# Last layer of an eight-core transformer stack: output projection per sweep, own features picked out after the transposition, routing weights by Tanh, and a cross-attention whose layer norm and softmax sum are folded into neighbouring operations

## The chip, the cores and the metric

One Trainium2 chip, eight cores, one program. Each core computes its own 128 of the 1024 output rows (two sequences of 512 tokens, four cores to a sequence) and talks to no other. The metric is the time of one execution on the device in microseconds, that of the slowest core. TensorE (PE) does matrix products and transpositions, VectorE (DVE) and ScalarE (ACT) element-wise work, GpSimd (POOL) the powers and rotary products, and SyncE (SP) issues the transfers.

## What is computed

The reference is a stack of four pairs of attention and feed-forward on x of 2x512x128. The change lies in the third pair's last transformer layer (of four) and the fourth pair:

```python
# third pair, feed-forward: four decoder layers on h = layernorm(x)
for l in range(4):
    h = clip(h + attention(rms(h, ln1[l]), wq[l], wk[l], wv[l], wo[l]), -100, 100)   # 16 heads of 64, 4 key/value heads, causal
    h = clip(h + moe(rms(h, ln2[l]), wr[l], wg[l], wu[l], wd[l]), -100, 100)         # 8 experts, 2 used, width 256
x = x + h
# fourth pair
n = layernorm(x)
scores = where(mask == 0, -1e10, (n @ ctx.T) * 0.25)         # 77 context rows
x = x + softmax(scores) / (1 - DROP) @ ctx
n = layernorm(x)
mult1, mult2, idx = sparse_mixer_top2(n @ gate_w.T, 0.01)    # softmax over the logits that are within 2% of the best
x = x + sum over e of w_e * (silu(n @ w1[e].T) * (n @ w3[e].T)) @ w2[e].T            # 8 experts, width 512
```

## The kernel before

Every core holds its whole sequence (four tiles of 128 tokens) through layers 0 to 2, since keys and values need all tokens; from the last layer's queries on it computes only its own tile, which is slot `OWN` of `x`, `y` and `xn` and the columns `own_cols` of `xnT`. `own_is` is 1 for the core's own tile and 0 for the others.

**Order of the work.** `transformer_steps` gives each step of the early stages and the four layers a hand-written slot number, and the sorted list `STEPS` is walked by every engine: each runs the steps that it has a branch for, in that order, and waits on semaphores. So a step's slot decides what it stands behind in each engine's queue. What follows the last layer's routing is written out after the loop, engine by engine.

**Attention.** A sweep is one key/value group g of one query tile; its `rows` products give row maxima (`row_max`), its blocks of 128 keys give scores, `probs_block` (Exp) and `values`; `normalise` divides, `turn_out` transposes into a bank of PSUM, and ACT's `out` copies it to `oT2` (shown as `big`). In the last layer there are four sweeps of four blocks. `output_projection` then multiplies all eight 128-row parts of `oT2` with `wo_sb` (16 matmul records for one tile, as each float32 product is two passes).

**Norm and routing.** `normed` is square, power (POOL), scale, transposition (`features`), `tokens` (ACT, times `ln_w`, and a rounded copy `x_high`), `tokens_low` (DVE). For the own tile the last layer first picks the core's tile out of `y` (`select_own`, four operations), then does a second `normed` for it. `choose` and `choice_weights` turn logits into the weights of the two chosen experts with one Exp on ACT; experts use Silu. Exp and Silu are in different tables of ACT, hence the ACT_TABLE_LOAD records. In layers 1 and 2 the first half's routing lies between two experts of the other half.

**Spare banks.** `take_spare` hands out banks 4 and 7 in turn over the list of their users; each user waits until the reader of the user two before it is done.

**Experts' weights.** `stream` has eight slots of 384 KB for the layers' experts, `stream3` four slots of 768 KB for the fourth pair's; its experts 4 to 7 wait for the slot of experts 0 to 3:

```python
                elif e >= 4:
                    sp.wait_ge(own_down, NE + e - 3)
                sp.dma_start(stream3[:, e % 4, :], a["expert3_w"][e]).then_inc(ld_mw3[e % 4], 16)
```

**Own experts.** `own_experts` on PE runs up(0), up(1), down(0), up(2), down(1) and so on; ACT applies Silu to an `up`, DVE multiplies (`hmo`), and a `down` needs that product. DVE adds the results with their weights in `acc_own`. In the fourth pair all of DVE's routing stands before its first `hmo`, and ACT's Exp of the routing before its first Silu.

## Time and profile before

| what | value |
|---|---|
| time, 3 runs | 833.39, 833.7, 834.9 us, median 833.7 us |
| the profiled execution | 834.16 us; its slowest core (5) spans 832.4 us |
| spans of cores 0 to 7 | 824.9, 827.4, 830.4, 831.6, 824.5, 832.4, 831.6, 824.9 us |
| busy, core 5 | PE 687.4 us (83%), DVE 526.4 (63%), ACT 351.3 (42%), POOL 273.3 (33%) |
| chain that ended last | PE 60%, DVE 18%, issue 9%, POOL 6%, ACT 5%, DMA 1% |
| granted clock of TensorE, core 5 | mean 0.881 of full speed |

The 1.8 us between span and time are the launch and the end of the program, which no core's span holds. The share of busy time is a mean over stages: in the middle layers PE is busy nearly all the time, while in the first 300 us and behind 768 us it waits for other engines by turns. The granted clock is 1.00 (2.4 GHz) or 0.50 (1.2 GHz) at any moment; a value between is a stretch that holds both.

### The profile page before, as it was taken

How to read it: one execution, taken by the hardware profiler on the slowest of the kernel's cores; microseconds unless marked ns; L12 is line 12 of the kernel's file. 1: busy time of each engine (PE TensorE's matmuls, PEld its weight loads, DVE VectorE, ACT ScalarE, POOL GpSimd, SP SyncE). 2: the span in 40 equal slices, each digit the busy share in tenths (PEclk: the TensorE clock that was granted, in tenths of full speed). 3: DMA queues.
4: the chain of work that ended last, by engine and by line, in shares of the span. 5: the costliest groups of instructions: out<-in, count | busy, mean ns of one | idle time of the engine just before them, and what ended most of it. 6: DMA issues, size and time to landing. Idle time of an engine off the chain costs nothing.

```text
span 832.4 us, 13608 instructions; the slowest of 8 cores (824.5 to 832.4 us)
## 1 busy us (share of the span) xinstructions
PE 687.4 (83%) x4675; PEld 615.8 (74%) x4675; DVE 526.4 (63%) x1445; ACT 351.3 (42%) x743; POOL 273.3 (33%) x388
## 2 busy tenths in 40 slices
PE   4978597266769789899999889999979989589858
PEld 2867475145758778798999779899978879367747
DVE  4453856773686596766578885675987645662453
ACT  2312354121445465555455564444555523353221
POOL 6222632111464055455202653450145320441000
PEclk9967599557789899799999897999999999689869
DMA  7200000002050000000041000001300003500004
GB/s 213 66 1 1 0 2 0 1 0 83 1 174 4 1 23 13 12 1 2 27 133 32 23 12 1 1 26 58 97 22 12 13 26 96 208 1 1 2 0 156
DMA packets 13277, 32.15 MB, mean 39 GB/s; under 512 B 2917, under 2 KB 6143, under 8 KB 13082
## 3 DMA queue, kind: packets, MB, share of 16 engines
q1 hardware_dynamic: 13210, 31.28, 11.9%
q8 instruction: 39, 0.64, 0.3%
q14 instruction: 28, 0.23, 0.1%
HBM read 31.21 MB, written 0.07 MB: 38 GB/s over the span
## 4 chain that ended last, share of the span: by engine, by line
PE 60%; DVE 18%; issue 9%; POOL 6%; ACT 5%; DMA 1%; SPq 0%; POOLq 0%; DVEq 0%; ACTq 0%
PE psum L1369 10%; PE psum L1034 4%; PE psum L1427 4%; PE psum L1035 3%; PE psum L1036 3%; PE psum L1387 3%; PE psum L1312 3%; PE psum L1347 3%; PE psum L1340 3%; DVE q_parts L2170 2%; DVE negmax L2182 2%; PE psum L1453 2%; PE psum L1111 2%; POOL rot_cos L985 2%; POOL rot_sin L984 2%
## 5 line engine op out<-in xcount | busy, mean ns | idle before, releaser
L1369 PEld LDWEIGHTS psum<-v_ones,probs_block 128*128 128x128 f32 x1088 | 148.8, 201 | 11.7 <-issue 0.8
L1369 PE MATMUL psum<-v_ones,probs_block 128*128 128x65 f32 x1088 | 143.0, 278 | 0.0
L1691 ACT ACTIVATE probs_block<-psum 128x512 f32<-128x512 f32 x136 | 81.1, 599 | 108.1 <-PE psum L1347 106.7
L2182 DVE TENSOR_REDUCE negmax<-psum 128x2 f32<-128x1024 f32 (+3 forms) x104 | 88.0, 849 | 33.4 <-PE psum L1322 12.6
L997 POOL TENSOR_TENSOR q_shift<-ident,negmax 64x256 fp32r<-64x256 f32 x104 | 67.7, 651 | 112.7 <-issue 57.1
L984 POOL TENSOR_TENSOR rot_sin<-rot_sin,rope 128x256 f32<-128x256 f32 x80 | 61.1, 764 | 98.0 <-DVE rot_sin L2155 96.9
L1312 PE MATMUL psum<-k_high,q_parts 128*128 128x512 f32 (+3 forms) x208 | 59.4, 369 | 12.5 <-DVE negmax L2182 7.8
L2170 DVE TENSOR_TENSOR q_parts<-rot_cos,q_parts 64x256 fp32r<-64x256 f32 (+1 forms) x112 | 60.0, 536 | 13.2 <-ACT q_parts L1683 11.2
L985 POOL TENSOR_TENSOR rot_cos<-rot_cos,rot_sin 128x256 f32<-128x256 f32 (+1 forms) x88 | 64.4, 732 | 6.9
L1340 PE MATMUL psum<-q_parts,k_high 128*128 128x512 f32 x136 | 63.8, 469 | 2.9 <-DVE y L2227 2.9
L1347 PE MATMUL psum<-q_shift,k_low 128*128 128x512 f32 x136 | 59.9, 440 | 4.7 <-POOL q_shift L997 4.7
L1682 ACT CAST q_shift<-rot_cos 64x256 fp32r<-64x256 f32 (+1 forms) x112 | 43.7, 390 | 39.8 <-POOL rot_cos L985 38.4
L1034 PE MATMUL psum<-x_high,w_high 128*128 128x256 f32 x192 | 58.5, 305 | 0.6 <-issue 0.6
L977 POOL TENSOR_TENSOR rstd<-var_eps,half_power 128x2 f32<-128x2 f32 (+1 forms) x16 | 11.1, 691 | 142.9 <-DVE var_eps L2060 142.9
L1035 PE MATMUL psum<-x_high,w_low 128*128 128x256 f32 x192 | 54.9, 286 | 0.0
L1036 PE MATMUL psum<-x_low,w_high 128*128 128x256 f32 x192 | 54.7, 285 | 0.0
L1427 PE MATMUL psum<-stream,hmo 128*128 128x128 f32 x384 | 51.8, 278 | 1.6 <-DVE hmo L2218 1.6
L2154 DVE TENSOR_TENSOR rot_cos<-psum,rope 128x256 f32<-128x256 f32 x80 | 33.5, 419 | 26.3 <-PE psum L1036 25.6
L1793 ACT ACTIVATE sil<-psum 128x512 f32<-128x512 f32 x48 | 28.7, 598 | 47.5 <-PE psum L1036 45.3
L1427 PEld LDWEIGHTS psum<-stream,hmo 128*128 128x128 f32 x384 | 46.7, 191 | 2.7 <-DVE hmo L2218 2.6
L1312 PEld LDWEIGHTS psum<-k_high,q_parts 128*128 128x128 f32 x208 | 34.0, 204 | 17.3 <-issue 9.9
L2218 DVE TENSOR_TENSOR hmo<-psum,sil 128x512 f32<-128x512 f32 x48 | 32.9, 686 | 20.6 <-ACT sil L1793 18.1
(367 smaller groups left out, 1632.2 us busy)
## 6 DMA issues: line engine op xcount, KB each, us to landing
stream<-in_expert_w SPq DMA_DIRECT2D x32, 384.0 KB, 3.2
stream<-in_expert_w SPq DMA_DIRECT2D x8, 768.0 KB, 5.9
aw<-in_attn_w SPq DMA_DIRECT2D x16, 224.0 KB, 2.5
wo_sb<-in_wo SPq DMA_DIRECT2D x4, 512.0 KB, 3.6
rope<-in_rope SPq DMA_DIRECT2D x1, 1024.0 KB, 5.3
nv_space<-in_nvw SPq DMA_DIRECT2D x1, 768.0 KB, 11.2
work<-in_l1wq SPq DMA_DIRECT2D x1, 512.0 KB
work<-in_l1wk SPq DMA_DIRECT2D x1, 512.0 KB
```

Of the source, the lines that this page charges most:

```text
L984: link(pool.tensor_tensor(to_s, to_s, angle, ALU.mult))
L985: pool.tensor_tensor(to_c, to_c, to_s, ALU.add).then_inc(rope_done, 1)
L1034: pe.matmul(to, w[0], x_high[:, cols], start=True, stop=False)
L1035: pe.matmul(to, w[1], x_high[:, cols], start=False, stop=False)
L1036: return pe.matmul(to, w[0], x_low[:, cols], start=False, stop=True)
L1312: pe.matmul(to, q_parts[:, g, 2 * pair + e, query_cols_in_half(l, qt)], k_high[:, g, 0:n], start=e == 0 or not pair_in_bank(i), stop=False)
L1340: pe.matmul(to, k_high[:, g, tok(kb)], q, start=True, stop=False)
L1347: pe.matmul(to, k_low[:, g, tok(kb)], q_shift[:, g, :, query_cols_in_half(l, qt)], start=False, stop=True).then_inc(block_full, 1)
L1369: mm = pe.matmul(bank[5 + i % 2][:, h * VC:(h + 1) * VC], probs_block[:, b % PBUFS, tok(h)], v_ones[:, g, kb, :], start=first and h == 0, ...
L1427: mm = pe.matmul(bank[output_bank(l, h, e, n)][:, tok(t)], hmo[:, n % 2, c * HS + t * P:c * HS + (t + 1) * P], stream[:, e, 2 * FF2 + c * ...
L1691: nc.scalar.activation(probs_block[:, b % PBUFS, :], bank[2 + b % SBUFS], ACT.Exp).then_inc(block_exp, 1)
L2182: nc.vector.tensor_reduce(negmax[:, i % 3, 2 * pair:2 * pair + 2], scores, AX.X, ALU.max, negate=True).then_inc(max_done, 1)
```

## The change

1. The last layer's output projection is cut into one piece per sweep (`own_wo`), two of the eight parts each, into columns 384 to 511 of the bank that the sweep's transposed output stands in; DVE adds each piece to `y` (`own_add`). The step `wo` of the last layer goes.
2. The own tile is picked out of the transposed features `xnT` (`own_first`, `own_second`), so its own square, power, scale and transposition go; `select` on `y` stays, later.
3. Routing weights of two experts are 0.5 + 0.5 tanh and 0.5 - 0.5 tanh in place of Exp and a reciprocal; in the fourth pair Exp(g) becomes (1 + t)/(1 - t) with t = tanh(g/2).
4. The fourth pair's keys are centred and scaled once, early (`context_sums3` on PE, `context3` on DVE). x itself is transposed, and the scores are multiplied by 1/std; Exp subtracts the maximum by its bias and gives the sum; the division comes with the addition to x, behind the product.
5. The fourth pair's routing uses wider operations; its first Silu and `hmo` stand before the weights' last operations; tables are loaded ahead by small activations on a dummy.
6. Experts 4 to 7 of the fourth pair go to slots of `stream` that the layer-3 experts have left. Accumulations start from y or x and end in x.

```diff
+            if SWEEPS[i][0] == LAST:
+                at(last + 1.9, "own_wo", i)
+                at(last + 2.2, "own_add", i)
...
+    us(41, "context_sums3")
+    us(42, "context3")
...
-    at(start + 1.06, "select", LAST)
-    normed(start + 1.79, LAST, 0, OWN_HALF)
+    at(start - 3, "own_first")
+    at(start + 2.18, "own_second")
+    at(start + 2.38, "own_high")
+    at(start + 2.53, "own_low")
+    at(start + 4.73, "select", LAST)
...
-    output(end + 0.99, LAST, OWN_HALF)
+    normed(end + 2.84, LAST, 1, OWN_HALF)
...
+        def expert3(e):
+            if e < 4:
+                return stream3[:, e, :]
+            return stream[:, 2 * (e - 4):2 * (e - 4) + 2, :].rearrange("p a n -> p (a n)")
...
-                    sp.wait_ge(own_down, NE + e - 3)
-                sp.dma_start(stream3[:, e % 4, :], a["expert3_w"][e]).then_inc(ld_mw3[e % 4], 16)
-            sp.wait_ge(x_final, 3)
+                    sp.wait_ge(own_down, 2 * (e - 4) + 2)
+                sp.dma_start(expert3(e), a["expert3_w"][e]).then_inc(ld_mw3[e] if e < 4 else ld_mw[2 * (e - 4)], 16)
+            sp.wait_ge(own_acc, 2 * NE)
...
+            def own_projection(i):
+                _, g, _ = SWEEPS[i]
+                pe.wait_ge(ld_wo, LAST * 16 + 16)
+                pe.wait_ge(oT2_ready, number("out", i))
+                for j in (2 * g, 2 * g + 1):
+                    mm = pe.matmul(bank[5 + i % 2][:, OWN_WO], oT2[:, j, 0:P], wo_sb[:, j, :], start=j == 2 * g, stop=j == 2 * g + 1)
+                mm.then_inc(own_projected, 1)
...
+                elif part == "context_sums3":
+                    to = take_spare("context_sums3", (), SC)
+                    pe.wait_ge(consts_pool, 3)
+                    pe.wait_ge(ld_c, 32)
+                    pe.matmul(to, ones[:, :], ctxT[:, :], start=True, stop=True).then_inc(mean_full, 1)
...
+            pe.wait_ge(x_final, 1)
+            pe.transpose(bank[7][:, 0:P], x[:, OWN, :], ident[:, :]).then_inc(own_tp, 1)
             pe.wait_ge(own_xT, 1)
-            pe.matmul(bank[0][:, 0:SC], xnT[:, own_cols], ctxT[:, :], start=True, stop=True).then_inc(products3, 1)
-            pe.wait_ge(shifts3, NORMED3)
+            pe.matmul(bank[0][:, 0:SC], xnT[:, own_cols], ctx3T[:, :], start=True, stop=True).then_inc(products3, 1)
+            pe.wait_ge(probs_exp3, EXP3)
...
-                    nc.scalar.activation(rt[:, 1, 0:nt], rt[:, 0, 0:nt], ACT.Exp).then_inc(top_exp, 1)
+                    nc.scalar.activation(rt[:, 1, 0:nt], rt[:, 0, 0:nt], ACT.Tanh, scale=-0.5).then_inc(top_exp, 1)
...
+            def own_features_chosen(h):
+                mine = xnT[:, own_cols]
+                dve.wait_ge(rms_xT, number("tokens", LAST, 0, h))
+                for i in half_tiles(h):
...
+                        ins = nc.vector.scalar_tensor_tensor(mine, xnT[:, tok(i)], own_is[:, i:i + 1], mine, ALU.mult, ALU.add)
...
+            own_stats()
...
+            link(nc.vector.scalar_tensor_tensor(probs3[:, :], bank[0][:, 0:SC], rstd[:, OWN:OWN + 1], fill3[:, :], ALU.mult, ALU.add))
+            nc.vector.tensor_reduce(max3[:, :], probs3[:, :], AX.X, ALU.max, negate=True).then_inc(shifts3, 1)
...
+            nc.vector.scalar_tensor_tensor(x[:, OWN, :], bank[5][:, 0:P], rec3[:, :], x[:, OWN, :], ALU.mult,
+                                           ALU.add).then_inc(x_final, 1)
```

**What stands where now.** In the rows below L numbers are lines of the kernel that the rows are of; brackets name semaphores waited for; `big` is `oT2`.

PE at the end of the last layer's first sweep, before: the transposition of the sweep's output (`ident,attn_out`), then the next sweep's block.

```order
L1369 MATMUL psum<-v_ones,probs_block 128x65 x3
L1377 MATMUL psum<-ident,attn_out 128x128 [waits out_normed]
L1377 MATMUL psum<-ident,attn_out 128x128
L1340 MATMUL psum<-q_parts,k_high 128x512 [waits block_exp]
L1342 MATMUL psum<-own_blocks,ident_bf 128x512
L1347 MATMUL psum<-q_shift,k_low 128x512 [waits shift_ready]
```

The same place of the changed kernel:

```order
L1395 MATMUL psum<-v_ones,probs_block 128x65 x3
L1403 MATMUL psum<-ident,attn_out 128x128 [waits out_normed]
L1403 MATMUL psum<-ident,attn_out 128x128
L1412 MATMUL psum<-wo_sb,big 128x128 [waits outT_ready,ld_wo]
L1412 MATMUL psum<-wo_sb,big 128x128
L1364 MATMUL psum<-q_parts,k_high 128x512 [waits block_exp]
```

The sweep's piece of the projection stands directly behind the transposition whose copy by ACT it waits for; this is so after each of the first three sweeps, and after the fourth it stands where the eight products of `wo` stood.

PE at about 78 us, before, behind the last query product of the second pair's first half (`x_low,l1wq_high`):

```order
L1036 MATMUL psum<-x_low,l1wq_high 128x256
L1128 MATMUL psum<-bias_row,one_row 128x128 [waits ld_biases,q2_out]
L1128 MATMUL psum<-bias_row,one_row 128x128
L1145 MATMUL psum<-w2T,outs 128x128 [waits ternary_done,relu_done]
L1145 MATMUL psum<-w2T,outs 128x128 x7
L1196 MATMUL psum<-keyB,work 128x154 [waits ctx_max,prepared_out,q2_out]
```

and in the changed kernel:

```order
L1057 MATMUL psum<-x_low,l1wq_high 128x256
L1523 MATMUL psum<-ctxT,ones 128x77 [waits ld_ctx,consts_pool,q2_out]
L1149 MATMUL psum<-bias_row,one_row 128x128 [waits ld_biases,q2_out]
L1149 MATMUL psum<-bias_row,one_row 128x128
L1166 MATMUL psum<-w2T,outs 128x128 [waits ternary_done,relu_done]
L1166 MATMUL psum<-w2T,outs 128x128 x7
```

The new product has taken the spare bank that `stage_out` (`bias_row`) had, so that `stage_out` takes the other one and waits for one more copy of the queries.

ACT from the last layer's routing (`rt`) to the end, before:

```order
L1787 ACTIVATE rt<-rt 128x1 [waits top_gap]
L1705 ACT_TABLE_LOAD
L1705 ACTIVATE sil<-psum 128x256 [waits own_up] x2
L1705 ACTIVATE sil<-psum 128x256 [waits own_h,own_up] x6
L1798 COPY xnT<-psum 128x128 [waits own_tp]
L1802 ACT_TABLE_LOAD
L1802 ACTIVATE probs<-probs 128x77 [waits shifts3]
L1804 COPY probs3T<-psum 77x128 [waits products3]
L1798 COPY xnT<-psum 128x128 [waits own_tp]
L1807 ACTIVATE hot<-hot 128x2x8 [waits shifts3]
L1705 ACT_TABLE_LOAD [waits own_h]
L1705 ACTIVATE sil<-psum 128x512 [waits own_up]
```

and in the changed kernel from the load behind the layer's eight Silus:

```order
L1842 ACT_TABLE_LOAD
L1842 ACTIVATE table<-half_power 128x1 [waits consts_pool]
L1846 COPY xnT<-psum 128x128 [waits own_tp]
L1850 ACTIVATE probs,sum<-probs,max 128x77 [waits shifts3]
L1852 COPY probs3T<-psum 77x128 [waits products3]
L1853 ACT_TABLE_LOAD
L1853 ACTIVATE table<-half_power 128x1
L1846 COPY xnT<-psum 128x128 [waits own_tp]
L1747 ACTIVATE sil<-psum 128x512 [waits own_h,own_up]
L1857 ACTIVATE hot<-hot 128x2x8 [waits shifts3]
L1747 ACTIVATE sil<-psum 128x512 [waits own_h,own_up] x7
```

Both later loads stand ahead of a copy that waits for PE, and the first Silu ahead of the routing's activation (`hot`). In all ACT has 14 table loads where it had 18: the two pairs around the routing in layers 1 and 2 are gone, one load each side of it.

## Rows read from the trace of the kernel before

All rows are of core 5, the slowest.

**Rows 1.** Stretches: us, busy us and records per engine, PEclk, DMA share, GB/s.
```profile
740.00:760.00 20.00, 19.58 (x128) 15.25 (x126) 11.58 (x23) 9.64 (x24) 6.09 (x11) 1.00 0.00 1
...
770.10:773.80 3.70, 3.62 (x16) 3.44 (x16) 0.03 (x1) 0.00 (x0) 0.00 (x0) 0.55 0.02 4
...
779.00:781.00 2.00, 2.00 (x15) 2.00 (x14) 1.06 (x5) 1.13 (x3) 0.00 (x0) 0.68 0.00 0
...
806.00:808.00 2.00, 2.00 (x13) 2.00 (x13) 1.41 (x9) 0.88 (x2) 0.00 (x0) 0.60 0.00 0
```

**Rows 2.** Timeline at 78 us: start, us, engine, line, operation.
```profile
77.92 0.84 ACT L1593 ACTIVATE work<-psum,l1bqk 128x256 f32<-128x256 f32 x2
78.04 0.71 PE L1128 MATMUL psum<-bias_row,one_row 1*128 1x128 f32 x4
```

**Rows 3.** Timeline behind the routing of layer 1's first half.
```profile
430.36 0.69 DVE L2218 TENSOR_TENSOR hmo<-psum,sil 128x512 f32<-128x512 f32 x1 [0.27 <-ACT sil L1793]
...
431.10 1.16 PE L1427 MATMUL psum<-stream,hmo 128*128 128x128 f32 x8 [0.33 <-DVE hmo L2218]
```

**Rows 4.** Timeline from the last layer's first norm to its first rows.
```profile
712.59 1.13 DVE L2095 SCALAR_TENSOR_TENSOR y<-y,own_is 128x128 f32<-128x128 f32 x3
713.20 0.48 ACT L1635 ACTIVATE xnT<-psum,ln_w 128x256 f32<-128x256 f32 x1 [5.79 <-PE psum L1270]
...
715.10 0.42 DVE L2127 TENSOR_TENSOR x_low<-xnT,x_high 128x256 fp32r<-128x256 f32 x1
...
722.35 2.01 DVE L2170 TENSOR_TENSOR q_parts<-rot_cos,q_parts 64x128 fp32r<-64x128 f32 x4 [0.56 <-ACT q_parts L1683]
...
724.72 1.05 PE L1312 MATMUL psum<-k_high,q_parts 128*128 128x512 f32 x2
```

**Rows 5.** Timeline at the end of the last layer's first sweep.
```profile
749.88 0.48 PE L1340 MATMUL psum<-q_parts,k_high 128*128 128x512 f32 x1
750.16 0.38 ACT L1697 COPY big<-psum 128x256 f32<-128x256 f32 x1 [0.46 <-PE psum L1377]
```

**Rows 6.** The chain that ended last, from 770 us: start, us, what.
```profile
770.11 3.63 PE psum L1387 x16
...
777.32 3.36 PE psum L1453 x16
...
791.48 0.30 DVE x L2390
...
793.32 0.36 DVE xn L2386
793.72 0.34 PE psum L1547
...
795.23 0.25 DVE probs L2397
...
796.35 0.28 ACT probs L1802
...
797.43 0.51 PE psum L1554
...
799.12 0.30 DVE x L2407
...
807.33 1.28 ACT L1705
...
810.10 1.16 PE psum L1441 x8
...
830.09 0.29 DVE x L2435
```

**Rows 7.** Timeline of the fourth pair's experts, first products and last ones.
```profile
802.64 6.17 PE L1453 MATMUL psum<-xnT,stream 128*128 128x128 f32 x32
...
824.97 2.05 PE L1453 MATMUL psum<-xnT,stream 128*128 128x128 f32 x16 [0.31 <-DMA stream<-in_expert_w]
```

**Rows 8.** One line's instructions: ns, min/median/max; an activation with a pointer bias.
```profile
L1585 ACT ACTIVATE outs<-psum,b1c x8: 468/472/479, 54.7 to 73.2; 128x256 f32<-128x256 f32 x8
```

More of the change, by code:

```diff
@@ L416 @@
 BY_NUMBER = {(part, n): key for (part, key), n in NUMBER.items()}
-READER = {"ln_features": "x_low", "maxima": "maxima_out", "context_turn": "context_features", "stage_out": "add",
+READER = {"ln_features": "x_low", "context_sums3": "context3", "maxima": "maxima_out", "context_turn": "context_features", "stage_out": "add",
           "ternary_up": "relu", "query2": "query2_out", "values2": "values2_out", "input3": "input3_out",
@@ L1363, in block_values @@
                     pe.wait_ge(oT2_ready, number("out", i - 2))
+                if first and l == LAST and g >= 2:
+                    pe.wait_ge(own_added, number("own_add", i - 2))
                 if first and experts_before(i, 2):
@@ L1698, in out_features, with own_silu_of @@
                                bank[5 + i % 2][:, 0:2 * P].rearrange("p (j n) -> p j n", j=2)).then_inc(oT2_ready, 1)
-            def own_silus(base, n):
-                for k in range(base, base + NE):
-                    act.wait_ge(own_up, k + 1)
-                    if k >= 2:
-                        act.wait_ge(own_h, k - 1)
-                    nc.scalar.activation(sil[:, k % 2, 0:n], bank[k % 2][:, 0:n], ACT.Silu).then_inc(own_silu, 1)
+            def own_silu_of(k, n):
+                act.wait_ge(own_up, k + 1)
+                if k >= 2:
+                    act.wait_ge(own_h, k - 1)
+                nc.scalar.activation(sil[:, k % 2, 0:n], bank[k % 2][:, 0:n], ACT.Silu).then_inc(own_silu, 1)
             act.wait_ge(consts_pool, 1)
@@ L1771, in _ @@
                     tokens_out(*key)
+                elif part == "own_high":
+                    act.wait_ge(own_chosen, 1)
+                    nc.scalar.copy(x_high[:, own_cols], xnT[:, own_cols]).then_inc(own_rounded, 1)
                 elif part == "aw_high":
@@ L1793, in _ @@
                     nc.scalar.activation(sil[:, n % 2, :], bank[gate_bank(n)], ACT.Silu).then_inc(silu2, 1)
-            own_silus(0, FF2)
+            for k in range(NE):
+                own_silu_of(k, FF2)
+            act.wait_ge(consts_pool, 1)
+            nc.scalar.activation(table[:, :], half_power[:, 0:1], ACT.Exp)
             def own_features_out(k):
@@ L1800, in _ @@
             own_features_out(1)
-            act.wait_ge(shifts3, SHIFTED3)
-            nc.scalar.activation(probs3[:, :], probs3[:, :], ACT.Exp).then_inc(probs_exp3, 1)
+            act.wait_ge(shifts3, MAX3)
+            nc.scalar.activation(probs3[:, :], probs3[:, :], ACT.Exp, bias=max3[:, :], accum_out=sum3[:, :]).then_inc(probs_exp3, 1)
             act.wait_ge(products3, TURNED3)
             nc.scalar.copy(probs3T[:, :], bank[3][0:SC, 0:P]).then_inc(probs_exp3, 1)
+            nc.scalar.activation(table[:, :], half_power[:, 0:1], ACT.Silu)
             own_features_out(2)
+            own_silu_of(NE, FF3)
             act.wait_ge(shifts3, GAP3)
-            nc.scalar.activation(hot[:, 0:2, 0:1, :], hot[:, 0:2, 0:1, :], ACT.Exp).then_inc(probs_exp3, 1)
-            own_silus(NE, FF3)
+            nc.scalar.activation(hot[:, 0:2, 0:1, :], hot[:, 0:2, 0:1, :], ACT.Tanh, scale=0.5).then_inc(probs_exp3, 1)
+            for k in range(NE + 1, 2 * NE):
+                own_silu_of(k, FF3)
         @block.vector
@@ L2248, in own_experts @@
                                             ALU.mult).then_inc(own_h, 1)
+                    if k == base and after_first is not None:
+                        after_first()
                     if k > base:
```

159 lines of the change are left out of this document (96 added, 63 removed).

## The prediction, made before the changed kernel ran

> **What bounds the kernel now.** I read the stretches first. In the last layer's attention PE has work for 19.58 of 20 us at the full clock [rows 1], so there a product added is time added, and so is a pause. Before and behind that stretch no engine is full. The timelines of those places show engines taking turns, and the chain that ended last passes through them: from 770 us it goes from the projection's 16 records through DVE, ACT and PE one at a time [rows 6]. So an edit in the tail is worth the hand-overs that it takes out, and one in the attention what PE issues. The sum is made against the profiled execution, 834.16 us, which is 0.46 us above the median of the three runs.
>
> **Early product for the keys.** At 78 us PE ends the query products and starts `stage_out` at 78.04, while ACT is still copying the last two query tiles until 78.76 [rows 2]. The new product takes the bank that `stage_out` had; `stage_out` now needs the other one, whose reader is that last copy. It starts at about 78.8: +0.8 us, and the product itself fits into the pause. DVE's four small operations stand where it waits for `stage_out`. The scores behind need the same copy and follow in PE's order, so nothing hides it: +0.8 us (0 if a later wait has slack, 0.8 at most).
>
> **Tanh.** In layers 1 and 2 a load of 1.28 us (its length at 807.33 [rows 6]) behind the first half's routing delays a Silu; the `hmo` behind it waits 0.27 us, and PE's down product 0.33 [rows 3]. With the table kept, `hmo` follows DVE's own work at once: 0.27 us twice, -0.5 us. The rest of the 5.1 us of four loads (4 x 1.28) lies beside PE's products. The routing's DVE work is one short operation less and is hidden by the same products. The Trainium skill (ScalarE: Activation LUTs, What ACT_TABLE_LOAD costs) prices each switch of set at about 2.66 us with its drain; the trace has the same 1.28 us load. By that price the four would give 10.6 us, and the sum would be near 818 us.
>
> **Own features from the transposed ones.** Before, the features are in SBUF at 713.68 (713.20 + 0.48), but DVE is at the selection of y and the second norm, and x_low of the half starts only at 715.10 [rows 4]. Now two selections of 0.38 each (1.13 / 3) follow at 713.72, and x_low starts at about 714.5: 0.6 us earlier. The own tile's x_low follows at once instead of behind another transposition. That would bring the own queries some 3 us forward, but their rotary products queue on POOL behind the keys', and the selection of y now takes 1.4 us of DVE (0.28 + 1.13) directly ahead of the `q_parts` that the rows need (at 722.35 before, rows at 724.72 [rows 4]). Going through POOL, ACT and DVE in their orders I get `q_parts` from 721.4 and the rows at 723.3: -1.4 us (between -0.6, the earlier x_low alone, and -2.5, if the selection finds a gap).
>
> **Projection per sweep.** In the attention PE goes from a sweep's transposition straight to the next block. ACT's copy of the transposed output starts at 750.16 and takes 0.38 [rows 5]. The piece of the projection stands directly behind the transposition, so PE waits until 750.54 plus a hand-over of 0.05. Before, the next block was issued at 749.88 and streamed in when the transposition was through, just ahead of ACT's start: a pause of 0.45. Then four matmul records: eight of this size take 1.16 us with their start at the full clock (at 810.10 [rows 6]), so 0.58. Together 1.0 us, three times, in a stage with nothing to spare: +3.0 us (1.5 if the pause is filled by work already in flight, 3.6 if the start costs more). Behind PE's wait stand the next scores; ACT's Exp and DVE's maxima only move with them. What this buys is at the end: 16 records took 3.63 us [rows 6], at a mean clock of 0.55 [rows 1]. Four now start where these did, before most of the fall: 0.7 us (0.58 at the full clock, 0.91 at a quarter of 3.63). -2.9 us.
>
> **Clock.** Of the projection's 3.63 us between attention and experts 0.7 stay, so PE is quieter there and the experts of layer 3 may come up from 1.2 to 2.4 GHz later. Before, they started at 777.32 [rows 6] and the full clock was back at about 780.3 (0.68 in 779 to 781); in the fourth pair, after a long quiet stretch, they started at 802.64 and it was back at 807.6 (0.60 in 806 to 808) [rows 1, 7]. If the first start becomes like the second, 2 us more at half speed cost 1 us. I take +0.4 (0 to 1.0).
>
> **Fourth pair, attention.** Before, x is ready at 791.78 and the attention's result is added from 799.12 on: 7.34 us [rows 6]. Now two paths start from x: stats and POOL as before, ready for DVE at 793.32, and x itself through the same transposition, copy and product that took from 793.72 to 795.23, so 1.51 us, ready at 793.33. They end together. Scale-and-fill and maximum are two of the four operations that took 1.12 (795.23 to 796.35): 0.56, at 793.89. Exp took 0.28; a pointer bias adds 0.1 (0.472 against the copy's 0.38 [rows 8, 5]), and the sum's read-out is not in the trace on ACT: between nothing and a second pass of 0.28, I take 0.1. PE transposes at 794.4, and from there to the addition 1.69 us stay (797.43 to 799.12): 796.1. -3.0, and 0.1 back for the wider addition: -2.9 us. The sum's reciprocal lies beside the transposition, the loads beside the norm (1.28 against 1.5 and more). Without that cover a load would cost its 1.28.
>
> **Fourth pair, experts.** PE starts its first two ups at 802.64 and is through at 808.81, then waits for `hmo` until 810.10 [rows 7, 6], because the load at 807.33 and the Silu stand behind the whole routing. Between 802.64 and that load lie 22 small operations of DVE and one of ACT, some 0.2 each; eight of them go, so that the routing's last difference comes near 805.6. The first Silu now needs only up(0) and no load, and `hmo` ends near 807.5. PE goes on at 808.8: -1.3 us. The weights' last nine operations (1.9 us) end near 809.4, before the second `hmo` can start. The transfers of experts 4 to 7 start while layer 3's experts run, before 791, over 30 us ahead of the product that waits 0.31 for one [rows 7]: -0.3. The two additions that are folded away cost 0.3 each (0.29 at 830.09 [rows 6]): -0.6.
>
> **Sum.** +0.8 - 0.5 - 1.4 + 3.0 - 2.9 + 0.4 - 2.9 - 1.3 - 0.3 - 0.6 = -5.7 us: 828.5 us for the profiled execution, 828.0 us against the median.
>
> **Rivals.** *The pieces of the projection hide* (a gain more). ACT's copy is short and PE has products in flight; if the pause vanishes and the four records cost only their issue, the attention loses 1.5 and not 3.0, and with -2.5 at the rows the sum is -8.3: 825.4 us. Against it: the order puts nothing between transposition and piece. 0.17.
>
> *Each table load is worth its whole length* (the price of ScalarE's queue). If ACT's lateness in layers 1 and 2 carried on through the following experts, the four loads would give 5.1 instead of 0.5, the sum -10.3: 823.4 us. Against it: PE waits 0.33 once per layer and no more [rows 3]. It is the rule of the Trainium skill named above. 0.04.
>
> *The gain is half eaten*: clock and orders of the first 700 us shift by the early 0.8 us, the own queries gain nothing, and the pieces cost 1.2 each: -5.7 + 1.4 + 0.6 + 0.6 = -3.1, 830.6 us. 0.10.
>
> *The clock falls in the attention* (slower). It is at 1.00 from 740 to 760 [rows 1], and at 0.55 just after PE's pause at its end. If a pause at each of the three sweep ends brought on stretches at half speed, every 2 us of such a stretch cost 1. It would take 11.4 us at half speed to cancel the sum and 14.8 to be seen as slower; with 16 of the attention's us it is 836.0 us. The Trainium skill (TensorE: Matmul & The Clock Gate, Part 1) says that the throttled clock is the default and activity releases it; by this rule pauses speak against the change. Against it: the pauses are 0.45 us in stretches otherwise full. 0.06.
>
> *The change doesn't do what it says*: the saved hand-overs in the tail find another late partner, above all the read-out of Exp or POOL's power, and what the attention pays stays: the tail's -2.9 and -1.3 shrink to a third (+2.8), the pieces cost 1.2 each (+0.6), the clock 1.0 (+0.6): -1.7, 832.0 us, just within 0.2% of the median. 0.05.
>
> The forecast itself has 0.58, with its own range 826.5 to 829.7 from the bounds above, which partly cancel.
>
> **How the numbers follow.** 0.2% of 833.7 us is 1.7 us, about what this measurement can tell from no change. Faster: 0.58 + 0.17 + 0.04 + 0.10 = 0.89; same 0.05; slower 0.06. The range leaves out the last two and the table rival (0.15), and reaches from 1 us below the first rival (its bounds add up to that) to the third: 824.4 to 831.0 us.
>
> **What would show it.** `stage_out` with `bias_row` at about 78.8. No load around the routing in layers 1 and 2, and 14 loads. From the last layer's features (`xnT`, 713.20) to its first rows (724.72) 10.1 us instead of 11.5 [rows 4]. From those rows to the (last) piece of the projection 48.4 instead of 45.4 (770.11), with a PE wait for ACT's copy of 0.4 to 0.5 three times. From there to the layer's first expert product (777.32) 4.3 instead of 7.2 [rows 6]. x ready to attention added 4.4 instead of 7.3. No wait for `hmo` over 0.3 at the first down product, and none for the transfer. I am wrong if the clock of the attention stage leaves 1.00, if ACT's copies lie behind an Exp so that PE's pause grows to 1 us, or if the changed phase of the first 700 us moves the cores by more than these few us.

## The result and the profile after

The changed kernel takes 827.1 us against 833.55, a ratio of 0.9915 (95% interval 0.9894 to 0.9936): 6 to 7 us less. The forecast was 828.0. (One of its four launches, 863 us with one die at a lower clock, is left out of the ratio.) The time is right; of the terms behind it two are not, and they cancel, which is luck. The table shows it. It follows the profiled launch through stages marked by PE's instructions, as the median over the eight cores.

| from, to (us) | before | after | forecast |
|---|---|---|---|
| start to `stage_out` with `bias_row` | 76.8 | 77.5 | +0.8 |
| to the end of layer 2's second half of experts (clock time) | 704.5 | 703.2 | +0.3 |
| the same on the slowest core | 709.4 (core 5) | 704.5 (core 3) | +0.3 |
| from there to the last layer's first rows | 15.4 | 14.1 | -1.4 |
| to the last values product | 43.9 | 48.4 | +3.0 |
| to the first own expert product | 8.6 | 6.6 | -2.5 (with the clock's 0.4) |
| to the transposition (x after, xn before) | 16.7 | 14.8 | |
| to the product for the routing | 8.45 | 7.5 | -3.2 with the row above |
| to the end of the last down product | 27.6 | 25.5 | -1.9 |

From the end of layer 2's experts the median core gains 3.6 us where the terms gave 6.0. The slowest core was 4.9 us earlier at that point already, where the terms gave it 0.3 later. So the missing part lies in the attention, and a gain that I had not seen lies in layers 1 and 2.

The head of the page and the stretches of core 3, the slowest after, which answer to [rows 1]:

```profile
span 823.4 us, 13604 instructions; the slowest of 8 cores (819.5 to 823.4 us)
```
```profile
740.00:760.00 20.00, 18.89 (x121) 14.51 (x120) 8.57 (x17) 7.71 (x18) 3.91 (x7) 1.00 0.00 1
...
770.00:774.00 4.00, 1.22 (x5) 0.88 (x5) 1.60 (x8) 0.67 (x2) 0.56 (x1) 0.54 0.00 0
774.00:778.00 4.00, 4.00 (x23) 4.00 (x24) 2.30 (x15) 2.25 (x4) 0.00 (x0) 0.61 0.00 0
778.00:782.00 4.00, 4.00 (x38) 4.00 (x37) 1.96 (x7) 1.15 (x3) 0.00 (x0) 1.00 0.37 71
```

In the attention PE now has work for 18.89 of 20 us, before for 19.58; the clock stays at 1.00 from 740 to 760 us, so the slower rival did not come. Timeline at 77 us, against [rows 2]: `stage_out` waits for the queries' last copy.

```profile
75.96 0.36 PE L1523 MATMUL psum<-ctxT,ones 128*128 128x77 f32 x2
77.05 0.71 PE L1149 MATMUL psum<-bias_row,one_row 1*128 1x128 f32 x4 [0.73 <-ACT work L1636]
```

From the last layer's features to its rows, against [rows 4]: `xnT`, the own columns selected from it, y's selection, the queries' parts, the rows. From 708.06 to 718.46 there are 10.4 us; before there were 11.5, forecast were 10.1. The three operations of y's selection take 2.04 us at their new place; before they took 1.13.

```profile
708.06 0.47 ACT L1678 ACTIVATE xnT<-psum,ln_w 128x256 f32<-128x256 f32 x1 [5.54 <-PE psum L1291]
...
708.57 0.74 DVE L2166 SCALAR_TENSOR_TENSOR xnT<-xnT,own_is 128x128 f32<-128x128 f32 x2 [1.10 <-ACT xnT L1678]
...
715.09 2.04 DVE L2155 SCALAR_TENSOR_TENSOR y<-y,own_is 128x128 f32<-128x128 f32 x3
...
717.15 1.20 DVE L2245 TENSOR_TENSOR q_parts<-rot_cos,q_parts 64x128 fp32r<-64x128 f32 x4
...
718.46 1.19 PE L1336 MATMUL psum<-k_high,q_parts 128*128 128x512 f32 x2 [0.22 <-DVE q_parts L2245]
```

The end of a sweep, against [rows 5]. The transposition starts at 745.00, the next block at 746.38.

```profile
745.00 0.39 PE L1403 MATMUL psum<-ident,attn_out 128*128 128x128 f32 x2
745.43 0.37 ACT L1740 COPY big<-psum 128x256 f32<-128x256 f32 x1 [0.46 <-PE psum L1403]
745.94 0.68 PE L1412 MATMUL psum<-wo_sb,big 128*128 128x128 f32 x4 [0.55 <-ACT big L1740]
746.38 0.48 PE L1364 MATMUL psum<-q_parts,k_high 128*128 128x512 f32 x1
```

The fourth pair's attention, against [rows 6]: the two paths that start from x meet at L2483.

```profile
787.83 0.29 DVE L2477 TENSOR_TENSOR x<-x,y 128x128 f32<-128x128 f32 x1
...
788.86 0.45 PE L1591 MATMUL psum<-ctx3T,xnT 128*128 128x77 f32 x2 [0.35 <-ACT xnT L1846]
789.07 0.58 POOL L1031 TENSOR_TENSOR rstd<-var_eps,half_power 128x1 f32<-128x1 f32 x1
789.75 0.30 DVE L2483 SCALAR_TENSOR_TENSOR probs<-psum,rstd,fill 128x77 f32<-128x77 f32 x1 [1.08 <-POOL rstd L1031]
...
790.35 0.36 ACT L1850 ACTIVATE probs<-probs,max 128x77 f32<-128x77 f32 x1 [1.54 <-DVE max L2484]
790.61 0.19 ACT L1850 ACTIVATION_READ_ACCUMULATOR probs<-probs,max 128x1 f32 x1
...
790.85 0.50 PE L1593 MATMUL psum<-ident,probs 128*77 128x128 f32 x1 [1.54 <-ACT probs L1850]
...
792.60 0.35 DVE L2489 SCALAR_TENSOR_TENSOR x<-psum,rec,x 128x128 f32<-128x128 f32 x1 [1.42 <-PE psum L1595]
```

From x ready (788.12) to the attention's addition (792.60) there are 4.48 us; forecast 4.4, before 7.34. POOL's power ends at 789.65, so the normalisation's path is the later of the two by 0.34 us (the scores are through at 789.31).

The fourth pair's experts, against [rows 7]: PE's first down product follows its ups without a wait, the last expert's products have no wait for a transfer, and one addition is left.

```profile
796.24 6.09 PE L1488 MATMUL psum<-xnT,stream 128*128 128x128 f32 x32
...
800.77 0.69 DVE L2319 TENSOR_TENSOR hmo<-psum,sil 128x512 f32<-128x512 f32 x1 [1.57 <-ACT sil L1747]
...
802.17 1.06 PE L1476 MATMUL psum<-stream,hmo 128*128 128x128 f32 x8
...
816.46 1.95 PE L1488 MATMUL psum<-xnT,stream 128*128 128x128 f32 x16
```

### The profile page after: what moved, and what is told of

Read it like the earlier page. It is cut to its first block, busy times and chain, and to the rows that moved or that the text cites. A ratio compares the mean times of both kernels' runs of the same rounds, so it can differ in the third digit from the quotient of the medians.

```text
span 823.4 us, 13604 instructions; the slowest of 8 cores (819.5 to 823.4 us)
## 1 busy us (share of the span) xinstructions
PE 682.3 (83%) x4676; PEld 610.7 (74%) x4676; DVE 523.8 (64%) x1432; ACT 345.7 (42%) x741; POOL 273.3 (33%) x387
## 4 chain that ended last, share of the span: by engine, by line
PE 62%; DVE 19%; issue 8%; POOL 6%; ACT 4%; DMA 1%; SPq 0%; POOLq 0%; DVEq 0%; ACTq 0%
PE psum L1395 9%; PE psum L1462 5%; PE psum L1055 4%; PE psum L1056 4%; PE psum L1057 4%; PE psum L1488 3%; PE psum L1336 3%; DVE q_parts L2245 3%; PE psum L1422 3%; DVE negmax L2257 3%; PE psum L1371 3%; PE psum L1364 2%; PE psum L1132 2%; POOL rot_cos L1006 2%; POOL rot_sin L1005 2%
## 5 line engine op out<-in xcount | busy, mean ns | idle before, releaser
L1395 PEld LDWEIGHTS psum<-v_ones,probs_block 128*128 128x128 f32 x1088 | 144.9, 196 | 11.3 <-issue 0.8
L1395 PE MATMUL psum<-v_ones,probs_block 128*128 128x65 f32 x1088 | 139.5, 273 | 0.0
L2257 DVE TENSOR_REDUCE negmax<-psum 128x2 f32<-128x1024 f32 (+3 forms) x104 | 87.9, 849 | 32.9 <-PE psum L1346 11.9
L2245 DVE TENSOR_TENSOR q_parts<-rot_cos,q_parts 64x256 fp32r<-64x256 f32 (+1 forms) x112 | 59.1, 528 | 13.6 <-ACT q_parts L1726 11.6
```

The source lines that it names most:

```text
L1395: mm = pe.matmul(bank[5 + i % 2][:, h * VC:(h + 1) * VC], probs_block[:, b % PBUFS, tok(h)], v_ones[:, g, kb, :], start=first and h == 0, ...
L2245: ins = nc.vector.tensor_tensor(head[other], rotary(rot_c, slot, l, h, j)[mine], head[mine].bitcast(F32), ALU.subtract)
L2257: nc.vector.tensor_reduce(negmax[:, i % 3, 2 * pair:2 * pair + 2], scores, AX.X, ALU.max, negate=True).then_inc(max_done, 1)
```

## The experiments

All are compared with the kernel before on their own chip. The edits are made to the changed kernel unless the text says otherwise. For stages the text gives medians over eight cores of the profiled launch, as in the table above.

### Each piece of the projection later

```diff
-                at(last + 1.9, "own_wo", i)
-                at(last + 2.2, "own_add", i)
+                at(last + 2.55, "own_wo", i)
+                at(last + 2.85, "own_add", i)
```

> The changed kernel with each piece of the projection (and its addition to y) moved behind the next sweep's first block and the values products that follow it; nothing else moves. Theory A (the place costs): in the changed kernel PE goes from the transposition (745.00) to the next block in 1.38 us instead of 0.14, because the piece stands directly behind ACT's copy. Moved, only the four matmul records stay, about 0.3 us each time: three times 0.9, about 2.7 us less than the changed kernel, the last layer's attention (rows to last values) 45.7 instead of 48.4 us. Theory B (the clock): the attention is longer because the full clock comes back 2.7 us later behind its first rows (13.9 instead of 11.2 us); then the move gives under 1 us and the stage stays above 47.5. Theory C: the pieces lie in a stage bound by DVE or ACT, the move gives nothing.

Measured: ratio 0.9896 (0.9881 to 0.9912), 824.6 us; the interval overlaps the changed kernel's, the stage is clear. Rows to last values: 45.5 us, 2.9 less than in the changed kernel, and theory A said 45.7. The next block now starts 0.14 us behind the transposition, and the piece stands between products that are ready (its timeline on core 3):

```profile
745.01 0.39 PE L1403 MATMUL psum<-ident,attn_out 128*128 128x128 f32 x2
745.15 0.48 PE L1364 MATMUL psum<-q_parts,k_high 128*128 128x512 f32 x1
...
745.93 1.00 PE L1395 MATMUL psum<-v_ones,probs_block 128*128 128x65 f32 x8
746.77 0.66 PE L1412 MATMUL psum<-wo_sb,big 128*128 128x128 f32 x4
747.19 0.47 PE L1364 MATMUL psum<-q_parts,k_high 128*128 128x512 f32 x1
```

Theory B falls as the main cause. A remnant of it is seen: five cores have 45.5 and three 46.6 us. On core 0 the clock row is back at full 12.1 us behind the first rows, on core 1 14.3 us behind them, and 2.2 us more at half clock are the 1.1 us of difference. The changed kernel has the same two groups, four cores each: 47.9 us where the clock is back 12.0 us behind the rows, 48.9 us where it is 14.2 us. So its median of 48.4 lies between them, and core for like core the place of the piece costs 2.4 us, three times the 0.80 us by which the next thing PE does starts later behind the transposition (0.94 instead of 0.14); the remaining 0.5 us is the clock's later return.

### The whole projection at the end

```diff
-            if SWEEPS[i][0] == LAST:
-                at(last + 1.9, "own_wo", i)
-                at(last + 2.2, "own_add", i)
...
-    normed(end + 2.84, LAST, 1, OWN_HALF)
+    output(end + 0.99, LAST, OWN_HALF)
```

> The changed kernel with the whole projection behind the last sweep again (16 records and one addition), all other edits kept. Theory A: the attention gives back 3.7 us (three times 1.24) or all of its 4.5, and the way from the last values to layer 3's first own expert product is 2.5 to 3 us longer: the kernel is 1 us faster than the changed one, within 0.2% of it. Theory B (the clock lengthened the attention, not the pieces): the attention stays above 47 us and the kernel is 2 us or more slower than the changed one.

Measured: ratio 0.9889 (0.987 to 0.9907), 824.0 us. The attention takes 44.1 us, the way from its last values to the first own expert product 8.5 instead of 6.6. So the projection per sweep, where the change put it, costs 4.3 us and gives back 1.9. That is 2.4 us by the stages and 3 us by the medians of the launches, whose intervals overlap. The 16 records take 3.45 us at a clock that falls within them, four take 0.68:

```profile
762.43 0.44 PE L1398 MATMUL psum<-ident,attn_out 128*128 128x128 f32 x2 [0.73 <-DVE attn_out L2263]
763.42 3.45 PE L1417 MATMUL psum<-wo_sb,big 128*128 128x128 f32 x16 [0.55 <-ACT big L1735]
```

Against the kernel with late pieces (45.5 + 6.4 = 51.9 against 44.1 + 8.5 = 52.6 us) the intervals don't tell which is better. Records moved into a full stretch cost 1.4 us there and give back 2.1 us at the end.

### The routing weights by Exp again

```diff
-                    nc.scalar.activation(rt[:, 1, 0:nt], rt[:, 0, 0:nt], ACT.Tanh, scale=-0.5).then_inc(top_exp, 1)
+                    nc.scalar.activation(rt[:, 1, 0:nt], rt[:, 0, 0:nt], ACT.Exp).then_inc(top_exp, 1)
...
-                nc.vector.tensor_scalar(rt[:, 2, 0:nt], rt[:, 1, 0:nt], 0.5, 0.5, ALU.mult, ALU.add)
-                link(nc.vector.tensor_scalar(rt[:, 3, 0:nt], rt[:, 1, 0:nt], -0.5, 0.5, ALU.mult, ALU.add))
+                link(nc.vector.tensor_scalar(rt[:, 2, 0:nt], rt[:, 1, 0:nt], 1.0, None, ALU.add))
+                link(nc.vector.reciprocal(rt[:, 2, 0:nt], rt[:, 2, 0:nt]))
+                link(nc.vector.tensor_tensor(rt[:, 3, 0:nt], rt[:, 2, 0:nt], rt[:, 1, 0:nt], ALU.mult))
```

> The changed kernel with the routing weights of layers 0 to 2 by Exp, addition, reciprocal and product again, so that the four loads between Exp and Silu in layers 1 and 2 come back; the last routing keeps Tanh. Theory A: 0.5 us slower (two waits of 0.27 us, four loads of 1.28 us beside PE's products otherwise). Theory B (the loads gave the 1.5 us by which the way from the first 77 us to the end of layer 2's experts got shorter): 1.5 us slower on the median core. Theory C (each load worth its length): 5 us slower.

Measured: ratio 0.995 (0.9929 to 0.9972), 830.6 us, so 3.5 us slower than the changed kernel. None of the three theories had this number. It is a mixture: three of its eight launches take 826.6 to 826.9 us, as the changed kernel does, and five take 830.6 to 832.3. Each of the five has a core whose mean granted clock is 0.876 or 0.877; the three have none. The end of layer 2's experts shows where: 705.8 us at the median, but from 702.0 to 708.9 over the cores. The clock in stretches of five us between 440 and 700 us tells the cores apart. In the kernel before, every one of the eight cores has a stretch below 1.00 either in 460 to 470 (three cores) or in 605 to 625 us (five); here six of eight have it; in the changed kernel and in the two experiments above none of 24.

The fall is not the same for all. Elsewhere every one of these kernels is at half clock for a while too, at about 495 us (three cores of the 24: 525) and at 680 to 690. Where the clock falls at 460 in this kernel and the one before, the stretch at 495 lasts 13.7 instead of 6.8 us and another of 3.4 us comes at 533. Summed between 440 and 700 us, the three cores of the kernel before that fall at 460 spend 27.2 us at half clock, its other five 17.0 to 20.4, and the cores of the changed kernel 6.8 to 13.6. The core that ends last here (7, 708.9 us) is the one that falls at 460.

### The product for the keys earlier

```diff
-    us(41, "context_sums3")
-    us(42, "context3")
+    us(31, "context_sums3")
+    us(33, "context3")
```

> The changed kernel with the product for the keys moved 16 us forward, behind the context's values, where the bank that the next stage takes has long been read; its four DVE operations move with it into a wait of DVE. Theory A (the price is the bank): stage_out with bias_row at 77 us starts 0.7 us after the queries' copy no longer but right behind the query products, and every later stage is 0.7 us earlier, less 0.3 for the product in PE's full stretch there: 0.4 us faster than the changed kernel on each core. Theory B (a later wait has slack): no change in the median core's span.

Measured: ratio 0.9917 (0.9903 to 0.9931), 825.9 us. `stage_out` starts without the wait for ACT (on core 3 at 76.56, one hand-over behind the last query product at 76.35), the median core reaches it at 76.6 instead of 77.5 us, and the end of its last down product is at 819.2 instead of 820.1. That is 0.9 us in these two profiled launches, more than theory A's 0.4; the ratios of the two kernels don't differ measurably. Over all the profiled launches the median core reaches `stage_out` at 77.0 to 77.7 us in the six kernels with the product where the change put it, at 76.5 to 76.7 in the three with the product earlier, and at 75.9 to 76.8 in the three with the order before, so single launches leave the price between 0.3 and 1.2 us.

### Tanh alone

The edit is the first experiment with Exp turned round, made to the kernel before.

> The kernel before with one edit, the routing weights of layers 0 to 2 by Tanh. Theory A (the clock): with Exp every core of the kernel before shows a stretch at half clock at 460 to 470 or at 605 to 620 us, 4 to 5 us long on the clock row, with Tanh none of 32 profiled cores of four kernels does. Then these stretches go, the slowest core is at 826 to 828 us less its margin of today, the whole 828 to 830 us. Theory B (the two waits alone): 0.5 us faster, 832.9 us, and the stretches stay. Theory C (other edits of the change removed the stretches): no change.

Measured: ratio 0.9948 (0.9927 to 0.9968), 830.3 us against 834.7 on this chip. This one edit gives 4.4 us; the forecast had 0.5. None of its eight cores has a stretch below 1.00 at either place, and between 440 and 700 us each of them spends 10.2 us at half clock. Over all launches in comparison the slowest core goes from 832.8 to 828.4 us and the median core from 827.7 to 824.5. Theory A holds; the time is just above its 828 to 830. One core of the profiled launch has a late end (below, with the transfers).

The rows, stretches of core 5 of the kernel before and of core 3 of the changed one. Columns are those of [rows 1]; the clock is the third number from the end.

```profile
460.00:465.00 5.00, 3.17 (x13) 2.17 (x14) 4.11 (x14) 2.38 (x6) 4.23 (x6) 0.78 0.16 46
465.00:470.00 5.00, 5.00 (x21) 4.57 (x20) 3.98 (x11) 3.67 (x10) 2.22 (x3) 0.53 0.02 3
...
505.00:510.00 5.00, 5.00 (x21) 4.51 (x21) 1.68 (x7) 1.20 (x3) 3.30 (x5) 0.50 0.00 2
```
```profile
460.00:465.00 5.00, 2.97 (x16) 2.21 (x17) 4.12 (x15) 2.85 (x7) 4.09 (x6) 1.00 0.15 46
465.00:470.00 5.00, 4.48 (x34) 4.07 (x32) 4.68 (x14) 3.65 (x9) 2.46 (x3) 1.00 0.02 5
...
505.00:510.00 5.00, 5.00 (x36) 4.57 (x36) 3.44 (x9) 3.50 (x9) 4.03 (x6) 1.00 0.00 0
```

PE is as quiet in both in 460 to 465 us (3.17 and 2.97 of 5), where the first sweeps of a half start. Before, 2.4 GHz turned into 1.2 there, and from 465 to 470 us PE got through 21 records instead of 34. From 505 to 510 us the core before is still at half clock, the core after is not.

### Whole projection at the end and the product earlier, together

Both edits above, in one kernel.

> The changed kernel with both moves that gave something: the whole projection behind the last sweep, and the product for the keys 16 us forward. Theory A (both prices are independent): 0.7 to 0.9 us below the kernel with the whole projection alone, about 823.1 us, the way from the last layer's first rows to the end unchanged. Theory B (starting phase of the clock decides between such small shifts): within 0.5 us of it, with single cores 1 us off either way.

Measured: ratio 0.9882 (0.9852 to 0.9911), 823.3 us, theory A's number; it lies only 0.6 us from the kernel with the whole projection alone, so the two theories aren't told apart.

### y's own rows selected later

This edit is made to the kernel of the experiment before.

```diff
-    at(start + 4.73, "select", LAST)
+    at(start + 15.6, "select", LAST)
```

> The kernel before this one (whole projection, product for the keys forward) with the selection of the own rows of y moved from ahead of the own queries' parts to behind the first sweep's maxima. Theory A (the selection stands in the way of the queries): DVE reaches the parts 1.1 to 2.0 us earlier, and from the end of layer 2's experts to the last layer's first rows there are 13.0 us instead of 14.2; 1.1 us faster. Theory B (the parts wait for POOL's rotated queries, not for DVE): under 0.4 us. Theory C: the four selections delay a maximum or a normalisation in the attention by as much, and the sum is nothing.

Measured: ratio 0.9865 (0.984 to 0.9891), 823.3 us; its interval overlaps that of the kernel that it was made to. The first rows come 13.6 us behind the end of layer 2's experts instead of 14.1: 0.5 us, between theory A's 1.2 and theory B's 0.4 and nearer to B. On core 3 DVE starts on the queries' parts 11.2 us behind that end instead of 12.7, but then takes 2.02 us for four of them where it took 1.20, since each waits for its rotated query:

```profile
714.32 2.02 DVE L2240 TENSOR_TENSOR q_parts<-rot_cos,q_parts 64x128 fp32r<-64x128 f32 x4 [0.79 <-ACT q_parts L1721]
...
716.68 1.05 PE L1333 MATMUL psum<-k_high,q_parts 128*128 128x512 f32 x2
```

So a sum of DVE's times (1.4 us before, 2.3 in the changed kernel) is no price; POOL and ACT stand close behind it. In the attention the four operations cost nothing that shows (43.7 us).

### The last routing's weights ahead of the first hidden product

```diff
-            own_experts(NE, FF3, x[:, OWN, :], x[:, OWN, :], mix)
+            mix()
+            own_experts(NE, FF3, x[:, OWN, :], x[:, OWN, :])
...
-            own_silu_of(NE, FF3)
             act.wait_ge(shifts3, GAP3)
...
-            for k in range(NE + 1, 2 * NE):
+            for k in range(NE, 2 * NE):
```

> The changed kernel with the last routing's weights wholly ahead of layer 3's own hidden products again: DVE mixes first and then makes the first hidden product, ACT's first Silu stands behind Tanh (no table load between). Theory A: the nine operations of DVE (1.9 us) come ahead of the first hidden product, PE is through with its first two ups before it and waits; the way from the logits to the end is 26.5 to 27.2 instead of 25.5 us, the kernel 1 to 1.7 us slower. Theory B (PE's two ups hide DVE's nine operations): within 0.3 us.

Measured: ratio 0.9912 (0.9891 to 0.9933), 826.7 us; from the routing's product to the end 25.4 us. Theory B: nothing is lost. DVE's last operation of the weights starts at 800.47, the first hidden product at 800.67, and PE is with its two ups until 801.52 (core 0):

```profile
795.79 5.73 PE L1488 MATMUL psum<-xnT,stream 128*128 128x128 f32 x31
...
800.47 0.17 DVE L2195 TENSOR_TENSOR comb_own<-hot 128x8 f32<-128x8 f32 x1
800.67 0.69 DVE L2318 TENSOR_TENSOR hmo<-psum,sil 128x512 f32<-128x512 f32 x1
801.41 1.16 PE L1476 MATMUL psum<-stream,hmo 128*128 128x128 f32 x8
```

What took away the wait for `hmo` in the change is thus not the new order; it leaves the table load ahead of the first Silu and the shorter routing, which no run tells apart.

### Dummy table loads

```diff
                     nc.scalar.activation(rt[:, 1, 0:nt], rt[:, 0, 0:nt], ACT.Tanh, scale=-0.5).then_inc(top_exp, 1)
+                    nc.scalar.activation(table[:, :], half_power[:, 0:1], ACT.Exp)
```

> The changed kernel with one dummy Exp of one column behind each Tanh of the routing in layers 0 to 2, so that ScalarE loads the same tables at the same places as with Exp, while DVE keeps the short form of the weights. Theory A (the loads themselves bring on the stretches at half clock, through the late Silu and the quiet PE behind it): the stretches at 460 to 470 or 605 to 620 us are back on most cores, and the time is 829 to 831 us, as with Exp. Theory B (DVE's reciprocal and product in the weights did it): no such stretch, 826 to 827 us.

Measured: ratio 1.0004 (0.9989 to 1.0019), 833.9 us. The loads alone take back the whole change, 6.8 us by the medians. The stretches are back on all eight cores (in 460 to 470 us on six of them, in 605 to 625 on all). Theory A holds for the loads, though its time was too low by 3; the path that it names, the late Silu and the quiet PE behind it, is not shown. ScalarE and then PE behind the routing of layer 1's first half (core 3), against [rows 3]:

```profile
429.14 0.20 ACT L1832 ACTIVATE rt<-rt 128x2 f32<-128x2 f32 x1 [1.16 <-DVE rt L2186]
429.37 1.28 ACT L1833 ACT_TABLE_LOAD   x1
430.66 0.20 ACT L1833 ACTIVATE table<-half_power 128x1 f32<-128x1 f32 x1
430.87 1.28 ACT L1839 ACT_TABLE_LOAD   x1
432.16 0.60 ACT L1839 ACTIVATE sil<-psum 128x512 f32<-128x512 f32 x1
```
```profile
433.54 0.71 PE L1462 MATMUL psum<-stream,hmo 128*128 128x128 f32 x4 [1.65 <-DVE hmo L2293]
```
```profile
460.00:465.00 5.00, 3.38 (x21) 2.76 (x20) 3.87 (x13) 0.48 (x1) 3.76 (x6) 0.90 0.00 0
465.00:470.00 5.00, 4.18 (x21) 3.27 (x20) 3.80 (x12) 3.38 (x10) 3.09 (x4) 0.76 0.17 49
...
615.00:620.00 5.00, 3.39 (x12) 2.41 (x11) 3.90 (x14) 1.00 (x2) 4.13 (x6) 0.76 0.12 28
```

Here the first load waits for the routing's gap, where with Exp it could run ahead of it (at 426.67 before, its Exp at 427.96). PE's wait is therefore 1.65 us in each of the two layers, where it is 0.33 in the kernel before and none shows in the changed one. That is 3.3 us of the 6.8, and 2.6 of the 3.3 by which this kernel is slower than the one with Exp. The clock is part of the rest: between 440 and 700 us the median core spends 15.4 us at half clock instead of 11.9, which is worth 1.8 us. The remaining 1.7 us are not accounted for.

### The transfers of layer 3's experts, beside Tanh

```diff
                 elif e >= 4:
-                    sp.wait_ge(own_down, NE + e - 3)
-                sp.dma_start(stream3[:, e % 4, :], a["expert3_w"][e]).then_inc(ld_mw3[e % 4], 16)
+                    sp.wait_ge(own_down, 2 * (e - 4) + 2)
+                sp.dma_start(expert3(e), a["expert3_w"][e]).then_inc(ld_mw3[e] if e < 4 else ld_mw[2 * (e - 4)], 16)
```

> The kernel before with two edits: the routing weights of layers 0 to 2 by Tanh, and layer 3's experts 4 to 7 loaded into the space of layer 2's own experts while these finish. Theory A (the wait for a transfer is large on the core that sets the end): without the two edits it is 0.3 to 0.5 us on three cores and 1.95 on one, with 3 us more behind it since the clock falls; it goes, no core's way from logits to the end is over 28 us, and the time is 827 to 828.5 us against 830.3 with Tanh alone. Theory B (0.3 us, as forecast): 830.0 us.

Measured: ratio 0.9933 (0.9907 to 0.996), 826.9 us. By the ratios it isn't told from Tanh alone (0.9948); by the medians it is 3.4 us lower, of which 1.4 us are a difference of the kernel before between the two sets of launches. The profiles are clear: the way from the routing's product to the end is 26.9 us on all eight cores, and with Tanh alone from 26.9 to 31.0. In that kernel three cores wait for a transfer, the slowest one 1.93 us, and its clock falls behind the wait; four of the eight cores of the kernel before do (0.32, 1.95, 0.31 and 0.50 us). PE of core 7 with Tanh alone, then the stretches behind it:

```profile
819.08 3.46 PE L1453 MATMUL psum<-xnT,stream 128*128 128x128 f32 x16 [1.93 <-DMA stream<-in_expert_w]
```
```profile
816.00:820.00 4.00, 2.07 (x17) 1.88 (x16) 0.95 (x2) 0.60 (x1) 0.00 (x0) 0.93 0.57 207
820.00:824.00 4.00, 4.00 (x25) 4.00 (x25) 0.73 (x2) 0.60 (x1) 0.00 (x0) 0.64 0.00 2
```

## Why the prediction held in its sum and not in its steps

**Early product for the keys (+0.8).** Right as far as single launches tell: the median core comes to `stage_out` 0.7 us later, core 3 waits 0.73 for the copy, and moving the product away took that wait out.

**Tanh (-0.5).** Wrong, and this is the step that failed: "The rest of the 5.1 us of four loads lies beside PE's products". The two waits of [rows 3] are there, but they are not the price. Tanh alone is worth 4.4 us at the kernel before, Exp put back 3.5 us, dummy loads 6.8. I read the wait that one core shows just behind the loads and did not look 30 us on, at the start of the next sweeps, where with the loads the clock falls for 3.4 to 6.8 us on nearly every core: on 22 of 24 cores in three kernels with loads, on none of 72 in nine kernels with Tanh and without dummies. On the cores that fall at 460 us further stretches follow, and in the kernel before and the one with Exp such a core ends last. The rival *each table load is worth its whole length* put 5.1 us on it and got 823.4 us in all; its mechanism, lateness that carries on through the following experts, is not what the rows show, but its size is nearer than mine. The rule of the Trainium skill (ScalarE: Activation LUTs, What ACT_TABLE_LOAD costs) would have given 10.6 us. The measured 3.5 to 6.8 lie between my 0.5 and that; the rows show the load's 1.28 us and the next activation 0.01 us behind it, and no drain apart from it.

What stays open is how loads at 427 us turn the clock at 462. PE is as quiet there with as without them. The runs show that the loads do it and DVE's form of the weights doesn't, not by which step: a delay of ScalarE or of PE of the same length without a load was not tried, so the lateness that they bring (0.33 to 1.65 us of PE's wait) is not told from the load itself.

**Own features (-1.4).** Measured 1.2 to 1.3 by the stage, 1.1 from the features on. The range held. The selection of y, put at 1.4 us, took 2.3 at its new place (0.27 + 2.04).

**Projection per sweep (+3.0 in the attention, -2.9 at the end).** The mis-sized term. The attention cost 4.5 us. The late pieces show the split: the records alone cost 1.4 (forecast 3 x 0.58 = 1.7), the place 2.4 (forecast 3 x 0.45 = 1.35), and 0.5 is the clock, which on four of the eight cores comes back 14.2 us behind the first rows (before: 11.2 to 12.1 on all eight). Some 0.2 us are not accounted for. The wait was measured from ACT's start at 750.16, but [rows 5] show the next block issued at 749.88 already, so the pause runs from there, and after the change it is 0.94 from transposition to piece instead of 0.14 to the block: 0.8 us, three times 2.4. The end gave 1.95 instead of 2.5. Together the edit is a loss of 2.4 us against the kernel with the whole projection, where the forecast had +0.1, or +0.5 with the clock's term.

**Clock (+0.4).** The clock is back at full 3.3 us behind layer 3's first own product on four cores (0, 2, 3 and 6) and 5.1 us behind it on the other four; before, it was 3.1 to 4.0 us on all eight. The way from that product to the transposition is 14.4 us on the first four and 15.2 on the others. So the term costs nothing on core 3, 0.8 us on half of the cores and 0.4 at the median, as forecast.

**Fourth pair, attention (-2.9, and -0.3 of the additions).** 2.8 to 2.9 of 3.2. The accumulator is read in an instruction of its own, 0.19 us, on the path: PE's transposition starts at 790.85, 0.05 behind it. My 0.1 for it was fair.

**Fourth pair, experts (-1.3, -0.3, -0.3).** 2.06 against 1.9 at the median. The wait for `hmo` is gone, by way of the load. The transfer's 0.3 is the number of the core that I had before me; on core 3 of the same profile it was 1.95 with a fall of the clock behind it, so on the core that happens to end last the term can be over 3 us.

The terms for the median core from layer 2 on were 2.4 us too good, the ones that decide which core is slowest (clock stretches, transfer) some 4 us too small. The forecast's time came out of both, by luck and not by its sum.

The kernel with the projection whole, the product earlier and y's selection later (0.9865) has the lowest ratio of all, nearly 4 us below the changed one by the medians; its interval (0.984 to 0.9891) just lies below the changed kernel's (from 0.9894).

## What to carry to other kernels

The time of a kernel on eight cores is that of its slowest core: compare a term over all cores of the profile before pricing it, since a wait of 0.3 us on one is 1.95 on another, and look at the clock in the stretches behind a removed stall, not only at the stall. A product that needs a copy of what PE has just made belongs behind the next block of work that is ready; directly behind the transposition it cost 0.8 us each time, one block on only its own records. Table loads between two functions that alternate are worth removing even where they seem to lie beside a busy PE; a dummy load put back is a cheap test of it.

## What the runs showed of the hardware that was not expected

- The same two quiet places of PE (in the two rows of 460 to 465 us shown with Tanh alone 2.97 and 3.17 of 5 us busy) left the clock at 2.4 GHz on all of 72 cores and took it to 1.2 GHz for 3.4 to 6.8 us on 22 of 24, by whether ScalarE had loaded tables some 30 us earlier. Three of the 22 in the kernel before then spent 27.2 us at 1.2 GHz between 440 and 700 us, where the changed kernel's cores spent 6.8 to 13.6.
- Transfers of the same size, issued from the same queue at the same place in the program, ended in time on some cores and up to 1.95 us late on others of the same launch.
- An activation with a sum takes a second instruction of 0.19 us that overlaps the first by 0.1 us (790.35 + 0.36, and 790.61), and what waits for the result starts behind it.
